# Four pieces of the first routed group moved into two full steps of the front

## The chip, the cores and the metric

The kernel runs on one core of a Trainium2 chip. The metric is the device time of one execution in microseconds (us). Before the change it is 202.11 us, the median of three runs (201.4 to 204.12).

## The reference

A decoder layer on x of shape (64, 64, 128) with a context of the same shape, all float32:

```python
x = x + attn(layernorm(x))      # sequences of 64 with blocks of 64: the sums over earlier blocks are
                                # empty, so what is left of attn is its projection bias
x = x + xattn(layernorm(x), ctx)   # q, k, v projections; softmax(q k / sqrt(128)) v per batch entry
logits = layernorm(x) @ router_w.T             # 32 experts
vals, idx = top_k(softmax(logits), 2)          # two experts for each of 4096 rows
x = x + sum over the two: val * (layernorm(x) @ expert_weights[idx])
```

## The kernel before, in words

The 4096 rows are 32 tiles of 128 rows, and four tiles are a quad (8 quads). Every engine has its own written-out instruction list, and semaphores order them against each other; nothing is planned by a scheduler, so the order in the file is the order on each engine.

**The front** is a software pipeline over `steps()` (line 294). Step i, 0 to 9, holds scores of quad i (p), softmax, values and router logits of quad i-1 (b), the choice of experts of quad i-2 (d) and the projection bias of quad i+1 (a). Steps 2 to 7 are full; step 8 holds quads 7 (b) and 6 (d) only, step 9 quad 7 (d) only. ScalarE's loop is at line 547, VectorE's at 828, TensorE's at 1096.

**Routing.** The rows of quads 0 to 6 are sent to their experts. Group 0 is tiles 0 to 11, group 1 tiles 12 to 27. VectorE works out a row number for each choice (`ridx`, L907), and POOL scatters the normalised rows `xn` (ScalarE, L570) with two indirect transfers a tile into a table in memory that has a region for each expert (L479). When a group is counted, VectorE builds a small table of the chunks that go beyond 128 rows an expert (`chunk_ends`, `chunk_tables`); TensorE transposes it (`table_rows`, L1067), VectorE writes it to SBUF (`table_to_sbuf`, L716), and SP reads addresses from it.

**Pieces.** The expert products of a group are cut into pieces of four chunks of 128 rows: 14 for group 0 (numbers 0 to 13), 16 for group 1 (14 to 29). `where(n)` tells whether a piece covers first chunks of four experts (one load, L411) or further chunks from the table (four loads, L418). A piece is loaded by SP into one of eight buffers (a load waits for the transposition of the piece eight before it), transposed by TensorE into a PSUM bank (`chunks_T`, L1078), copied to SBUF by VectorE (`dve_copy`, L822) or ScalarE (`act_copy`, L545), multiplied (`products`, L1092), evacuated by ScalarE and stored to memory by a transfer on ScalarE's queue (`put`, L536 and L539). Pieces 0 to 3 are woven into step 8, pieces 4 to 6 are begun in step 9, and the rest follows behind the loop in order of number. The second group's table is built in step 8 (VectorE) and transposed in step 9 (TensorE).

**The gathers.** POOL's list after the last scatter waits for the places of a group (`yidx`, end of `chunk_places`, L741) and for all stores of the group's pieces, and then fetches the products of each row, two gathers a tile (L490; the last quad of the routed rows by tiles, L496): 24 for group 0, then 32 for group 1. VectorE adds them, weighted, into x (`combine`, L814, and L995).

**The last quad** (quad 7) is not routed: TensorE multiplies it by all 32 experts (`dense_products`, L1204), and VectorE and ScalarE add the weighted results (L799, L803, L608).

```python
            for g in range(NGRP):
                pool.wait_ge(yidx_done, g + 1)
                for s in range(RING):
                    pool.wait_ge(y_out[s], stores_of(s, GROUP_PIECES[g][-1] + 1))
```

## Time and profile before

| | |
|---|---|
| median of three runs | 202.11 us (201.4 to 204.12) |
| the profiled execution's own time | 203.05 us |
| its span, first to last instruction | 201.3 us |
| mean granted clock of TensorE, share of full speed | 0.912 |
| busy: TensorE matmul / VectorE / ScalarE / POOL | 73% / 73% / 51% / 58% |
| scatters L479, 56 of them | 54.9 us busy |
| gathers L490 and L496, 48 and 8 of them | 49.2 us busy in L490 |
| POOL idle ahead of the first gather | 18.8 us |

The profile is one execution. Engines are named PE (TensorE matmul), PEld (its weight load), DVE (VectorE), ACT (ScalarE), POOL (GpSimd) and SP (SyncE); SPq and ACTq are the issue of transfers by those engines. A busy share is a mean over stages with different limits: the front and the gathers, for example, have different engines at work. POOL's instruction for an indirect transfer is only its issue; the data land later.

### The profile page before, as it was taken

The page shows a single profiled execution, that of the slowest core. Times are in us where ns is not written, and L with a number is a line of the kernel's source. Part 1 is how long each engine was busy: PE and PEld are TensorE (multiplying, and loading weights), DVE is VectorE, ACT ScalarE, POOL GpSimd, SP SyncE. Part 2 cuts the span into 40 slices and gives each one's busy share as a digit, 9 for nine tenths or more (in the row PEclk, how much of TensorE's full clock was granted, in tenths as well). Part 3 has the DMA queues.
Part 4 walks back from the last instruction along what each step waited for, and adds up shares of the span by engine and source line. Part 5 has one row for each costly group of instructions (what it writes and reads, how often), then busy time and mean ns, then how long its engine had stood idle before and what let it go on. Part 6 is the DMA issues. An engine that isn't in the chain of part 4 may idle for free.

```text
span 201.3 us, 4151 instructions
## 1 busy us (share of the span) xinstructions
PE 146.8 (73%) x1224; PEld 124.8 (62%) x1224; DVE 147.4 (73%) x648; ACT 103.0 (51%) x260; POOL 115.8 (58%) x134
## 2 busy tenths in 40 slices
PE   0897888887398788786999898868945989592000
PEld 0475565655276567686989797758935989591000
DVE  0986999997978989869667895243829799999410
ACT  2376678696357975733666557335531354433000
POOL 7000048777777777777500047777777777777710
PEclk9999999999859999998799999999996699969555
DMA  6699999951107751564788999987613132222610
GB/s 177 187 297 370 372 413 361 364 209 55 52 39 212 197 172 52 153 219 156 226 261 285 332 318 297 358 277 230 208 40 104 52 91 55 52 52 88 187 52 0
DMA packets 25494, 38.37 MB, mean 191 GB/s; under 512 B 3936, under 2 KB 11904, under 8 KB 25472
## 3 DMA queue, kind: packets, MB, share of 16 engines
q1 hardware_dynamic: 17232, 22.55, 34.4%
q0 software_dynamic: 3584, 7.35, 12.5%
q10 hardware_dynamic: 4656, 8.21, 11.0%
q8 instruction: 10, 0.16, 0.3%
q14 instruction: 12, 0.10, 0.2%
HBM read 20.27 MB, written 17.83 MB: 189 GB/s over the span
## 4 chain that ended last, share of the span: by engine, by line
PE 26%; POOL 22%; DVE 13%; ACT 12%; DMA 10%; issue 10%; SPq 1%; POOLq 1%; ACTq 0%; DVEq 0%
POOL yg L490 19%; DMA yg<-yrows,yidx 4%; PE pR L1188 4%; POOL yg L496 3%; PE pO L1130 3%; ACT scaled L583 3%; PE pN L1092 2%; PE pPT L1092 2%; PE pS L1138 2%; DMA xc<-xrows 2%; DMA yrows<-yc 2%; DMA pack_a<-in_pack_a 2%; PE pV L1167 2%; ACT xT L511 2%; ACT v L596 2%
## 5 line engine op out<-in xcount | busy, mean ns | idle before, releaser
L479 POOL DMA_INDIRECT xrows<-xn,ridx x56 | 54.9, 981 | 39.7 <-ACT xn L570 24.5
L490 POOL DMA_INDIRECT yg<-yrows,yidx x48 | 49.2, 1025 | 33.1 <-DMA yrows<-yc 18.8
L814 DVE SCALAR_TENSOR_TENSOR xres<-yg,gate,xres 128x128 f32<-128x128 f32 x48 | 13.7, 346 | 15.0 <-DMA yg<-yrows,yidx 14.7
L1092 PE MATMUL pPT<-W_all,xcT 128*128 128x128 f32 (+1 forms) x88 | 12.9, 293 | 1.7 <-ACT yc L536 1.6
L570 ACT ACTIVATE xn<-xres,nmr,rstd 128x128 f32<-128x128 f32 x32 | 13.1, 482 | 1.4 <-DVE nmr L894 1.3
L752 DVE BATCH_NORM_STATS2 stats<-xres 128x6 f32<-128x128 f32 x64 | 13.3, 278 | 0.2
L1092 PEld LDWEIGHTS pPT<-W_all,xcT 128*128 128x128 f32 x88 | 11.5, 204 | 2.6 <-issue 2.4
L803 DVE TENSOR_TENSOR xres<-xres,scaled_y 128x512 f32<-128x512 f32 x16 | 11.1, 693 | 2.6 <-ACT scaled_y L608 1.4
L1092 PE MATMUL pN<-W_all,xcT 128*128 (+1 forms) x72 | 9.9, 280 | 2.0 <-issue 1.3
L1092 PE MATMUL pV<-W_all,xcT 128*128 128x128 f32 (+1 forms) x80 | 10.9, 279 | 0.6 <-issue 0.6
L1204 PE MATMUL pO<-W_all,xnT 128*128 128x128 f32 x48 | 7.6, 309 | 5.0 <-DVE xres L799 5.0
L1110 PEld LDWEIGHTS pS<-ctxT,prep 128*64 128x64 f32 x128 | 4.8, 148 | 9.8 <-issue 6.1
L583 ACT ACTIVATE scaled<-pS,rstd 128x64 f32<-128x64 f32 x32 | 7.4, 315 | 6.6 <-PE pS L1138 6.6
L536 ACT ACTIVATE yc<-pPT 128x512 f32<-128x512 f32 x11 | 6.5, 594 | 7.8 <-PE pPT L1092 6.9
L1092 PEld LDWEIGHTS pN<-W_all,xcT 128*128 128x128 f32 x72 | 8.7, 191 | 2.8 <-issue 1.9
L1092 PEld LDWEIGHTS pV<-W_all,xcT 128*128 128x128 f32 x80 | 9.7, 191 | 1.2 <-issue 1.2
L1188 PE MATMUL pR<-prep,xnT 128*128 128x32 f32 x64 | 8.6, 278 | 2.5 <-ACT xnT L589 1.7
L1167 PE MATMUL pV<-pack_b,ctxT 128*128 128x128 f32 x64 | 10.3, 287 | 0.0
L1204 PEld LDWEIGHTS pO<-W_all,xnT 128*128 128x128 f32 x48 | 6.9, 221 | 5.3 <-DVE xres L799 5.2
L1188 PEld LDWEIGHTS pR<-prep,xnT 128*128 128x128 f32 x64 | 7.7, 191 | 3.7 <-ACT xnT L589 3.3
L1204 PE MATMUL pCK<-W_all,xnT 128*128 128x128 f32 x48 | 7.7, 311 | 2.6 <-DVE xres L799 2.6
L1105 PE MATMUL pCK<-ctxT,prep 128*128 128x512 f32 x16 | 9.2, 662 | 0.5 <-ACT prep L525 0.5
(186 smaller groups left out, 393.4 us busy)
## 6 DMA issues: line engine op xcount, KB each, us to landing
yrows<-yc ACTq DMA_DIRECT2D x30, 256.0 KB, 3.3
xrows<-zeros SPq DMA_DIRECT2D x2, 2048.0 KB, 19.6
xc<-xrows SPq DMA_DIRECT2D x16, 256.0 KB, 3.0
xc<-xrows SPq DMA_DIRECT2D x56, 64.0 KB
out<-xres SPq DMA_DIRECT2D x7, 256.0 KB
xrows<-xn,ridx POOLq DMA_INDIRECT x56
yg<-yrows,yidx POOLq DMA_INDIRECT x56, 2.8
ctxT<-in_ctx_T SPq DMA_DIRECT2D x3, 256.0 KB, 3.7
```

The lines of the kernel that those rows point to most:

```text
L479: pool.indirect_dma_start(xrows[g], bass.IndirectOffsetOnAxis(ap=ridx[:, t, k:k + 1], axis=0), xn[:, t, :], None).then_inc(scat[g], 16)
L490: pool.indirect_dma_start(yg[:, t, k, :], None, yrows[g], bass.IndirectOffsetOnAxis(ap=yidx[:, t, k:k + 1], axis=0)).then_inc(yg_in[q][k], 16)
L570: act.activation(xn[:, t, :], xres[:, t, :], ACT.Identity, bias=nmr[:, j:j + 1], scale=rstd[:, 1, i * TQ + j:i * TQ + j + 1]).then_inc(xn_ ...
L583: last = act.activation(scaled[:, j, :], sc_ps[:, j, :], ACT.Copy, scale=rstd[:, 0, t:t + 1])
L752: last = dve.bn_stats(stats[:, w, j, :], xres[:, q * TQ + j, :])
L803: last = dve.tensor_tensor(xres[:, tiles(ROUTED), :], xres[:, tiles(ROUTED), :], scaled_y[e // 2 % 2][:, :, :], ALU.add)
L814: last = dve.scalar_tensor_tensor(xres[:, t, :], yg[:, t, k, :], gate[:, t, k:k + 1], xres[:, t, :], ALU.mult, ALU.add)
L1092: last = pe.matmul(y_bank(n)[:, j * D:(j + 1) * D], xcT[n % 4][:, j * P:(j + 1) * P], W_all[:, ds(cols[j], D)], start=True, stop=True)
L1105: pe.matmul(pCK[:, :], wqk, ctxT[:, cols(p)], start=True, stop=True).then_inc(k_ps, 1)
L1167: last = pe.matmul(pV[:, j * D:(j + 1) * D], ctxT[:, t * P:(t + 1) * P], wvT, start=False, stop=j == TQ - 1)
L1188: last = pe.matmul(lg_ps[:, j, :], xnT[:, j * P:(j + 1) * P], r_T, start=True, stop=True)
L1204: last = pe.matmul(dense_bank(e)[:, j * D:(j + 1) * D], xnT[:, j * P:(j + 1) * P], W_all[:, e * D:(e + 1) * D], start=True, stop=True)
```

## The change

- `FRONT_PIECES` goes from 4 to 8. Pieces 0 to 3 (`EARLY`) are laid in the full steps 6 and 7, two a step: an A piece (0, 2), copied by ScalarE, and a B piece (1, 3), copied by VectorE. All four use the PSUM bank pXQ for their transposition and for their products.
- Step 8 holds pieces 4 to 7 where it held 0 to 3; step 9 finishes 7, transposes 8, 9 and 10 and does the products of 8.
- The second group's `chunk_ends` and `chunk_tables` leave step 8 and come behind the loop on VectorE, after copies 10 and 12; the table's transposition on TensorE comes behind piece 11's products. `row_shifts` and `row_shift_sums` of group 0 come ahead of them.
- `xn` of quad 7 leaves step 9 on ScalarE and comes behind `put(10)`; its transposition comes behind piece 13's products.
- Behind the loop VectorE's copies of group 1 are spread anew between the other work; copies 26 and 28 come ahead of `combine(0)`.
- Waits on banks are worked out by a helper (`last_before`) from the banks that pieces use.

The diff, cut to its core:

```diff
@@ -56,7 +56,10 @@
...
 GROUP_PIECES = [range(0, GROUP_START[1]), range(GROUP_START[1], ALL_PIECES)]
-FRONT_PIECES = 4
+EARLY_A = {6: 0, 7: 2}
+EARLY_B = {6: 1, 7: 3}
+EARLY = len(EARLY_A) + len(EARLY_B)
+FRONT_PIECES = EARLY + 4
 AHEAD = 3
@@ -343,6 +346,8 @@
...
         def by_vector(n):
+            if n in EARLY_A.values():
+                return False
             return n < FRONT_PIECES or n % 2 == 0
@@ -353,10 +358,18 @@
...
         def t_bank(n):
-            return [pXQ, pCK][n % 2] if n < FRONT_PIECES else [pXQ, pCK, pS, pO][n % 4]
+            if n < EARLY:
+                return pXQ
+            return [pCK, pXQ][n % 2] if n < FRONT_PIECES else [pCK, pXQ, pS, pO][n % 4]
         def y_bank(n):
+            if n < EARLY:
+                return pXQ
             return [pV, pPT][n % 2] if n < FRONT_PIECES else [pV, pPT, pN][n % 3]
...
+        def last_before(n, bank):
+            mine = bank(n)
+            return max([m for m in range(n) if bank(m) is mine], default=None)
@@ -560,20 +573,21 @@
...
                     act.activation(probT[:, :], pPT[:, :], ACT.Copy).then_inc(probT_done, 1)
+                if i in EARLY_A:
+                    act_copy(EARLY_A[i])
                 if i == NQ + 1:
-                    put(3)
-                    act_copy(5)
-                if d is not None:
+                    put(FRONT_PIECES - 1)
+                    act_copy(FRONT_PIECES + 1)
+                    put(FRONT_PIECES)
+                if d is not None and i <= NQ:
                     act.wait_ge(nmr_done, d + 1)
...
                 if i == NQ:
-                    put(0)
-                    put(1)
-                if i == NQ + 1:
-                    put(4)
+                    put(EARLY)
+                    put(EARLY + 1)
                 if p is not None:
@@ -584,6 +598,8 @@
...
                     add_proj_bias_T(a)
+                if i in EARLY_A:
+                    put(EARLY_A[i])
                 if b is not None:
@@ -596,8 +612,10 @@
...
                     norm_root(i + 1)
+                if i in EARLY_B:
+                    put(EARLY_B[i])
                 if i == NQ:
-                    put(2)
+                    put(EARLY + 2)
@@ -615,13 +633,19 @@
...
                 put(n)
-                if n == 6:
+                if n == FRONT_PIECES + 2:
+                    act.wait_ge(nmr_done, NQ)
+                    for j in range(TQ):
+                        t = ROUTED * TQ + j
+                        act.activation(xn[:, t, :], xres[:, t, :], ACT.Identity, bias=nmr[:, j:j + 1],
+                                       scale=rstd[:, 1, (NQ + 1) * TQ + j:(NQ + 1) * TQ + j + 1]).then_inc(xn_done, 1)
+                if n == 16:
                     act.wait_ge(lin_done, 1)
                     act.activation(lexp[:, tiles(ROUTED), :], lexp[:, tiles(ROUTED), :], ACT.Exp).then_inc(lexp_done, 1)
-                if n == 10:
+                if n == FRONT_PIECES + 6:
                     act.wait_ge(xn_last_ps, 1)
                     act.activation(xnT[:, :], pR[:, :], ACT.Copy).then_inc(xn_last_done, 1)
-                if n == 18:
+                if n == 25:
                     act.wait_ge(lin_done, 2)
@@ -841,6 +865,8 @@
...
                                       ALU.subtract).then_inc(sdiff_done, 1)
+                if i == NQ + 1:
+                    dve_copy(FRONT_PIECES)
                 if d is not None:
@@ -848,9 +874,7 @@
...
                 if i == NQ:
-                    dve_copy(0)
-                if i == NQ + 1:
-                    dve_copy(4)
+                    dve_copy(EARLY)
                 if d == GROUP_END[0] + 1:
@@ -906,7 +930,7 @@
...
                 if i == NQ:
-                    dve_copy(1)
+                    dve_copy(EARLY + 1)
                 if b is not None:
@@ -919,7 +943,8 @@
...
                 if i == NQ:
-                    dve_copy(2)
+                    dve_copy(EARLY + 2)
+                    dve_copy(EARLY + 3)
                 if d == GROUP_END[0]:
@@ -930,7 +955,7 @@
...
                     norm_stats(b, 1).then_inc(stat_done, 1)
-                if d is not None and d < ROUTED:
+                if d is not None and d < ROUTED - 1:
                     dve.wait_ge(osum_done, d + 1)
@@ -938,41 +963,38 @@
...
                     norm_aggr(i + 1)
-                if i == NQ:
-                    dve_copy(3)
+                if i in EARLY_B:
+                    dve_copy(EARLY_B[i])
                 if d == GROUP_END[0]:
...
                     chunk_tables(0)
-                if d == GROUP_END[1]:
-                    chunk_ends(1)
-                    chunk_tables(1)
...
-            dve_copy(6)
...
+            dve_copy(FRONT_PIECES + 2)
+            row_shifts(0)
+            row_shift_sums(0)
+            chunk_ends(1)
+            dve_copy(FRONT_PIECES + 4)
+            chunk_tables(1)
             table_to_sbuf(1)
-            dve_copy(8)
+            chunk_places(0)
+            dve_copy(14)
             gates(0, tiles(ROUTED))
-            dve_copy(10)
-            row_shifts(0)
+            dve_copy(16)
+            row_shifts(1)
+            dve_copy(18)
             gate_sums(0, tiles(ROUTED))
             expert_weights_last()
-            dve_copy(12)
-            row_shift_sums(0)
-            chunk_places(0)
-            dve_copy(14)
-            row_shifts(1)
+            dve_copy(20)
             row_shift_sums(1)
-            dve_copy(16)
+            dve_copy(22)
+            gates(1, slice(0, ROUTED * TQ))
+            dve_copy(24)
             chunk_places(1)
-            dve_copy(18)
-            gates(1, slice(0, ROUTED * TQ))
-            dve_copy(20)
-            dve_copy(22)
+            dve_copy(26)
+            dve_copy(28)
             gate_sums(1, slice(0, ROUTED * TQ))
-            dve_copy(24)
             dve.wait_ge(gate_done, 2)
             combine(0)
-            dve_copy(26)
-            dve_copy(28)
             combine(1)
@@ -1071,17 +1093,18 @@
...
                 pe.wait_ge(xc_in[buf], loads_of(n))
-                if n in (2, 3, 4, 5):
-                    wait_copied(pe, n - 2)
-                elif n >= 8:
-                    wait_copied(pe, n - 4)
+                if n < EARLY or n == EARLY + 1:
+                    wait(pe, yc_done, min(n, EARLY))
+                elif last_before(n, t_bank) is not None:
+                    wait_copied(pe, last_before(n, t_bank))
                 transposes(t_bank(n), xc[buf]).then_inc(xcT_ps, 1)
...
                 wait_copied(pe, n)
-                wait(pe, yc_done, n if n == FRONT_PIECES else n - 2 if n > FRONT_PIECES else n - 1)
+                if n >= EARLY and last_before(n, y_bank) is not None:
+                    pe.wait_ge(yc_done, last_before(n, y_bank) + 1)
                 if not further:
@@ -1094,11 +1117,11 @@
...
             for i, p, b, d, a in steps():
+                if i == min([*EARLY_A, *EARLY_B]):
+                    pe.wait_ge(wex_in, 16)
                 if i == NQ:
-                    pe.wait_ge(wex_in, 16)
                     pe.wait_ge(kT_done, NQ)
-                    chunks_T(0)
-                    chunks_T(1)
+                    chunks_T(EARLY)
                 if p is not None:
@@ -1117,10 +1140,14 @@
...
                     transposes(pPT, prob).then_inc(probT_ps, 1)
+                if i == NQ:
+                    chunks_T(EARLY + 1)
+                if i in EARLY_A:
+                    chunks_T(EARLY_A[i])
                 if d is not None and d < ROUTED:
...
                 if i == NQ:
-                    products(0)
+                    products(EARLY)
                 if b is not None:
@@ -1139,25 +1166,25 @@
...
                 if i == NQ:
-                    chunks_T(2)
-                    products(1)
+                    chunks_T(EARLY + 2)
+                    products(EARLY + 1)
                 if i == NQ + 1:
...
                     pe.wait_ge(xnT_done, NQ)
-                    products(3)
+                    products(FRONT_PIECES - 1)
                     for n in range(FRONT_PIECES, FRONT_PIECES + AHEAD):
                         chunks_T(n)
-                    products(4)
-                    pe.wait_ge(pick_done, ROUTED)
-                    table_rows(1, None)
+                    products(FRONT_PIECES)
                 if p is not None:
...
                               start=True, stop=False)
+                if i in EARLY_A:
+                    products(EARLY_A[i])
                 if b is not None:
@@ -1169,9 +1196,11 @@
...
                     value_tiles((0, 1))
+                if i in EARLY_B:
+                    chunks_T(EARLY_B[i])
                 if i == NQ:
-                    chunks_T(3)
-                    products(2)
+                    chunks_T(EARLY + 3)
+                    products(EARLY + 2)
                 if d == GROUP_END[0]:
@@ -1189,6 +1218,8 @@
...
                     value_tiles((2, 3)).then_inc(v_ps, 1)
+                if i in EARLY_B:
+                    products(EARLY_B[i])
             def transposes_last():
@@ -1209,7 +1240,10 @@
...
                 products(n)
-                if n == 9:
+                if n == FRONT_PIECES + 3:
+                    pe.wait_ge(pick_done, ROUTED)
+                    table_rows(1, None)
+                if n == FRONT_PIECES + 5:
                     transposes_last()
```

## Rows read from the trace of the kernel before

**Rows 1.** The page, chain that ended last, shares of the span by line.

```profile
POOL yg L490 19%; DMA yg<-yrows,yidx 4%; PE pR L1188 4%; POOL yg L496 3%; PE pO L1130 3%; ACT scaled L583 3%; PE pN L1092 2%; PE pPT L1092 2%; PE pS L1138 2%; DMA xc<-xrows 2%; DMA yrows<-yc 2%; DMA pack_a<-in_pack_a 2%; PE pV L1167 2%; ACT xT L511 2%; ACT v L596 2%
```

**Rows 2.** POOL timeline: start, us, engine, line, operation, count, [idle before <-releaser].

```profile
89.42 0.95 POOL L479 DMA_INDIRECT xrows<-xn,ridx  x1 [0.30 <-issue]
...
98.25 0.96 POOL L479 DMA_INDIRECT xrows<-xn,ridx  x1 [0.30 <-issue]
118.03 1.72 POOL L490 DMA_INDIRECT yg<-yrows,yidx  x1 [18.82 <-DMA yrows<-yc]
...
149.49 0.94 POOL L490 DMA_INDIRECT yg<-yrows,yidx  x1 [0.30 <-issue]
```

**Rows 3.** ScalarE timeline, steps 6 and 9 and the pieces.

```profile
68.30 0.93 ACT L583 ACTIVATE scaled<-pS,rstd 128x64 f32<-128x64 f32 x4 [0.34 <-PE pS L1138]
...
101.55 0.60 ACT L536 ACTIVATE yc<-pV 128x512 f32<-128x512 f32 x1 [0.46 <-ACT yc L536]
...
112.11 0.33 ACTq L539 DMA_DIRECT2D yrows<-yc  x1
...
140.64 0.33 ACTq L539 DMA_DIRECT2D yrows<-yc  x1
```

**Rows 4.** TensorE timeline, steps 8 and 9 and the pieces.

```profile
82.81 0.66 PE L1015 MATMUL pPT<-ident,prob 128*128 128x128 f32 x4 [0.97 <-ACT prob L552]
...
90.32 1.05 PE L1188 MATMUL pR<-prep,xnT 128*128 128x32 f32 x8 [0.38 <-DVE cnt L676]
92.95 1.15 PE L1092 MATMUL pPT<-W_all,xcT 128*128 x8 [1.58 <-ACT yc L536]
...
99.42 0.60 PE L1015 MATMUL pXQ<-ident,xc 128*128 128x128 f32 x4
99.86 1.06 PE L1092 MATMUL pV<-W_all,xcT 128*128 128x128 f32 x8
100.75 0.60 PE L1015 MATMUL pCK<-ident,xc 128*128 128x128 f32 x4
```

**Rows 5.** Busy by microsecond: length, PE, PEld, DVE, ACT, POOL, granted clock, DMA, GB/s.

```profile
95.00:96.00 1.00, 1.00 (x7) 1.00 (x6) 1.00 (x8) 0.50 (x1) 0.69 (x2) 0.50 0.63 55
```

**Rows 6.** VectorE timeline, steps 8 and 9, pieces and tail.

```profile
85.39 0.17 DVE L907 CAST ridx<-row_all 128x8 int32<-128x8 f32 x1
...
92.12 0.17 DVE L681 TENSOR_SCALAR cnt_i<-cnt 128x32 int32<-128x32 f32 x1
...
94.57 0.16 DVE L700 TENSOR_TENSOR ctab<-cact_row,cshift 128x1 f32<-128x1 f32 x1
...
95.03 0.68 DVE L822 COPY xcT<-pXQ 128x512 f32<-128x512 f32 x1
...
97.23 0.16 DVE L894 SCALAR_TENSOR_TENSOR nmr<-mv,rstd 128x4 f32<-128x4 f32 x1
...
103.54 0.95 DVE L706 TENSOR_TENSOR pick_all<-hot,shift 128x768 f32<-128x768 bf16 x1
...
107.06 0.94 DVE L711 TENSOR_REDUCE rshift<-pick_all 128x24 f32<-128x768 f32 x1
...
133.30 1.17 DVE L814 SCALAR_TENSOR_TENSOR xres<-yg,gate,xres 128x128 f32<-128x128 f32 x4 [5.00 <-DMA yg<-yrows,yidx]
...
184.66 2.38 DVE L814 SCALAR_TENSOR_TENSOR xres<-yg,gate,xres 128x128 f32<-128x128 f32 x8
...
193.71 0.35 DVE L995 SCALAR_TENSOR_TENSOR xres<-yg,gate,xres 128x128 f32<-128x128 f32 x1 [1.19 <-DMA yg<-yrows,yidx]
```

**Rows 7.** SP's issue timeline, loads of group 1 from the table.

```profile
101.44 1.91 SPq L418 DMA_DIRECT2D xc<-xrows  x4
...
126.85 1.94 SPq L418 DMA_DIRECT2D xc<-xrows  x4
```

**Rows 8.** Transfers issued at 112.0 to 112.5: count, KB, us to landing.

```profile
yrows<-yc ACTq DMA_DIRECT2D x1, 256.0 KB, 5.1
```

**Rows 9.** All 30 stores of L539.

```profile
DMA to landing us min/median/max: 2.1/3.3/5.8
```

## What is predicted

> **What bounds the kernel now.** I read the chain of waits first. It is a mixture in the front, but its largest single part, 19% of the span, is the train of gathers on POOL [rows 1]. The timeline of POOL comes next. POOL scatters without a break until 99.2 us (98.25 + 0.96), then stands still for 18.82 us until stores of expert outputs have landed, starts its first gather at 118.03 and from there only gathers; group 1's gathers start at 149.49, 31.46 us after the first [rows 2]. So after 118.03 the time is a train of 56 gathers with a short tail, and the question is when the train may start. Three things must be there: the scatters issued (99.2), the places of group 0's rows (written by VectorE), and the stores of all 14 pieces of group 0. The last of these is piece 13: its store is issued at 112.11 [rows 3], lands 5.1 us later [rows 8], and POOL starts 0.8 us after that. The gap is therefore the front of pieces 4 to 13, and that is what the change attacks. The VectorE rows of the tail show that nothing else binds there: the last full combine ends at 187.04, and the last addition, at 193.71, waits 1.19 for its gather [rows 6].
>
> **The two front steps with a pair of pieces each.** The step's loop closes over ScalarE. Added per step are one 512-wide copy (0.6 long, the next instruction starts 0.5 later) and two evacuations with their store: 0.60, and 0.46 until the store is issued and the next may start, 1.05 in all [rows 3]. The first copy finds the 0.34 that ScalarE waits for the scores [rows 3]; the two evacuations find nothing, since the first stands ahead of xnT and the second ahead of the next exponentials, both on the loop. In step 6 that is 0.5 + 2 x 1.05 - 0.34 = 2.3; in step 7, which adds no projection bias, about 1.9: together 4.2. The other engines hide beneath it: TensorE gets 2 x (0.44 + 0.89) = 2.7 a step [rows 4], VectorE one copy. From below it would be nothing, if all of it fell into waits; from above everything would be serial, 2 x (0.44 + 0.6 + 0.9 + 1.05) = 6 a step, 12 in all. I take 4.2, as the 0.34 is the only wait that the rows of ScalarE offer. The four stores, 256 KB each, go out beside POOL's scatter some 15 us earlier than now; their issue is inside the 1.05. SP has loaded these pieces long before, and each early transposition frees a load buffer, so pieces 8 to 13 load earlier, which hides.
>
> **POOL's queue past these steps.** POOL takes quad 6 at 89.42 [rows 2]; its row numbers, written at 85.4 to 85.6 [rows 6], come at 89.8. The scatter ends some 0.4 us later. That would delay group 1's loads, but those now wait for something later still (below), so I cost it at nothing.
>
> **Steps 8 and 9.** Step 8 weaves in four pieces as before, so its length stays (the sum of counts that it drops for quad 6, one short VectorE instruction, is nothing beside the wait for the chunks behind it). Logits of quad 7 go from 90.32 [rows 4] to 94.5. Piece 7's products follow without the 1.58 us wait for a bank [rows 4], and piece 8 is transposed by 96.8. Then VectorE sets the pace: copy 8, four maxima, norm and index work, 2.36 + 0.4 (95.03 to 97.39, and the maxima between 94.6 and 95.03); copy 10, 0.6; row shifts and their sums, 0.97 each; chunk ends and tables, 2.6 (92.12 to 94.73), with copy 12 inside, 0.6 [rows 6]. That is 8.5, so the second group's table is ready at 105.3.
>
> **The wait that the change adds.** TensorE's table transposition now stands behind piece 11's products. At 0.44 + 0.89 a piece these end near 102.6, so TensorE waits about 2.7 us, and queued behind it are the products of pieces 12 and 13, their evacuations, and the whole gather train. Then 0.2 for the table, 2 x 0.89 for the products and 0.6 for the evacuation [rows 3, 4]: issue at 107.9 with a full clock. The moved xn of the last quad (four pieces of 0.4 on ScalarE; POOL does not scatter this quad, so no queue waits for it), the exponentials, the last transposition and the places of group 0 (2.4 us, until about 108.2) lie in or beside this wait and cost nothing; without it, xn would cost its 1.6.
>
> **TensorE's clock.** After the 1.58 us wait ahead of 92.95 the granted clock was 0.50 a microsecond or two later, the 1.2 GHz level [rows 4, 5]; that loss goes from step 9. But the 2.7 us wait is longer, and in step 8 the wait of 0.97 for the exponentials [rows 4] grows to some 1.6, as the second transposition that stood ahead of it (0.44) now comes behind, and a store more stands ahead on ScalarE. At half clock the two products cost up to 1.8 more; between 0 and that I take 1.2, as the one shorter wait among the rows was followed by the low level. For step 8 I take 0.5, less than even odds of about 1.2. Piece 13's store is then issued at 109.6, 2.5 earlier than 112.11.
>
> **Landing of that store.** It took 5.1 with loads of group 1 streaming beside it [rows 8]; stores range from 2.1 to 5.8 with a median of 3.3 [rows 9]. The loads start later now, so I take 3.8. With the same 0.8 the train starts at 114.2 instead of 118.03: 3.8 us sooner. The Trainium skill, "DMA: Bandwidth & Descriptors", section "Anatomy of one DMA", gives a fit of about 2.0 us plus bytes over 436 GB/s, for transfers that GpSimd issues; as an estimate that is 2.6 us for 256 KB, and the sum by it would be 5.0 us instead of 3.8. The 5.1 of this store disagrees with it, the shortest row does not.
>
> **Behind the start.** Group 1's stores must have landed by 114.2 + 31.5 = 145.7. Its loads wait for the table in SBUF: the first table-driven load goes from 101.44 to about 106.7 (0.4 for transposition and copy of the table and an assumed 1.0 for reading addresses), and with the stream's own 27.35 us (101.44 to 128.79) [rows 7] the last is issued at 134.1. A landing of 3.3 (taken from the stores' median), transposition 0.4, copy 0.6, products 0.9, evacuation 0.6 and again 3.3 give 143.2: 2.5 us to spare, because copies 26 and 28 no longer stand behind a combine that waited 5.00 us for gathers [rows 6]. Combines 0 and 1 then run from about 137 and dense work from 141, as now; VectorE's slack of some 4 us at the end covers the 3.8.
>
> **Sum.** 3.8 us. The profiled execution took 203.05 (span 201.3), 0.94 above the median of the runs shown: 199.2 on its own scale, 198.3 on the median's. A measurement here tells about 2%, 4.0 us, from no change, so this lies just inside.
>
> **Rivals.** (1) A clean hand-over: no low clock and a landing of 2.7, between the shortest and the median. The train starts at 107.9 + 2.7 + 0.8 = 111.4, 6.6 sooner: 195.5. For it: the low clock came in only some places, and the shortest landing is 2.1; against it: TensorE's wait is certain by the sum. The fit of the Trainium skill's page named above points to this one. (2) The transfers of group 1 take over as the bound: if the 11.85 us from the last load's issue (128.79) to the last store's (140.64) [rows 3, 7] stay as they are, the last load at 134.1 means a last store that lands near 149.2, and group 1's gathers start where they do now: no change, 202. Against it: a 5.00 us wait in that stretch goes. (3) Slower: the pairs do not overlap with the front. Place: steps 6 and 7; price: up to 12 instead of 4.2, 7.9 more, so that rows, tables and train all come later: 202.1 - 3.8 + 7.9 = 206.2. It decides from 8.0 in all (no gain), and from 12 it is 2% slower. Against it: ScalarE's spacing above, and that two steps of 11 are near the 10.1 us that POOL needs for a quad (8 x 1.26, by 89.42 and 98.25, seven scatters apart). (4) The pieces laid early do not shorten the rest, as VectorE's table work takes their place as the bound entirely: it is in the sum; with a landing of 5.1 and both clock losses in full (1.8 and 1.2) the train starts at 116.8, and the gain is 1.2 us: 200.9.
>
> **Chances.** Forecast 0.50 (2.3 to 5.5 sooner, a third of it beyond 4.0); rival 1 0.23; rivals 2 and 4 0.19; rival 3 0.08. Faster by over 2%: 0.23 + 0.17 = 0.40; slower by over 2%: 0.06; within: 0.54. The range takes in rival 1 and most of 2, 194.8 to 202.0; the likeliest case's own range is 196.6 to 199.8.
>
> **What would show it.** Right: steps 6 and 7 of some 11 us, TensorE waiting 2 to 3 us for the table ahead of piece 12, the first gather near 114, no gap ahead of the 25th, the tail as before. Wrong: a gap on POOL ahead of group 1's gathers (rival 2), a scatter that ends beyond 103 (rival 3), a first gather before 112 (rival 1), or VectorE without waits up to the end.

## The result, and the profile after

The changed kernel takes 199.03 us (median of four runs, 198.74 to 203.59), the kernel before beside it 202.37 (201.4 to 204.12). The ratio is 0.986, 95% interval 0.983 to 0.989: 1.1 to 1.7% faster, less than the 2% that the prediction took as its bound. A second set on one chip gave 0.988 (0.984 to 0.993). The forecast was 198.3, range 194.8 to 202.0. The profiled execution took 198.97 (span 197.2). Some executions are disturbed and longer, one of the four here (203.59) and below the traced ones of e2 (204.1), e4 (201.97), e6 (202.29) and e9 (199.18): the ratios leave such runs out, the medians do not, and of these four traces only distances within the trace are used.

**POOL** of the changed kernel: start, length, engine, line, transfer, and the idle time ahead of it with what ended it. The rows are quad 6's first scatter, the last scatter, the first gather, the 24th, the 25th (the first of group 1) and the last.

```profile
89.45 0.96 POOL L492 DMA_INDIRECT xrows<-xn,ridx  x1 [0.31 <-ACT xn L586]
...
98.28 0.96 POOL L492 DMA_INDIRECT xrows<-xn,ridx  x1 [0.30 <-issue]
113.61 0.98 POOL L503 DMA_INDIRECT yg<-yrows,yidx  x1 [14.37 <-DMA yrows<-yc]
...
143.80 0.94 POOL L503 DMA_INDIRECT yg<-yrows,yidx  x1 [0.30 <-issue]
145.90 0.94 POOL L503 DMA_INDIRECT yg<-yrows,yidx  x1 [1.16 <-issue]
...
186.81 0.94 POOL L509 DMA_INDIRECT yg<-yrows,yidx  x1 [0.31 <-issue]
```

The scatter ends where it did, and the gathers start 4.42 sooner than the 118.03 of [rows 2]. But ahead of the 25th POOL stands 1.16 where every other gather of the train has some 0.30. In the kernel before that gather had no such gap. So 0.86 of the head start is given back: the 25th comes 3.59 before its 149.49. The profile names no releaser for this gap ("issue"), and POOL's list allows two: the places of group 1 and the stores of its pieces. The places were written 15 us earlier; the last store, issued at 141.45, landed 3.6 us later, 0.85 ahead of the gather:

```profile
130.40 0.18 DVE L765 CAST yidx<-yidx_f 128x32 int32<-128x32 f32 x1
```

```profile
yrows<-yc ACTq DMA_DIRECT2D x1, 256.0 KB, 3.6
```

So it was the stores.

**ScalarE**: the exponentials of steps 6, 7 and 8, the store of piece 13, and the last store of group 1.

```profile
64.11 0.82 ACT L565 ACTIVATE prob<-sdiff 64x256 f32<-64x256 f32 x2
74.89 0.84 ACT L565 ACTIVATE prob<-sdiff 64x256 f32<-64x256 f32 x2 [0.46 <-ACT yc L549]
85.48 0.84 ACT L565 ACTIVATE prob<-sdiff 64x256 f32<-64x256 f32 x2 [0.46 <-ACT yc L549]
...
108.00 0.33 ACTq L552 DMA_DIRECT2D yrows<-yc  x1
...
141.45 0.36 ACTq L552 DMA_DIRECT2D yrows<-yc  x1
```

Steps 6 and 7 now last 10.78 and 10.59, against 8.81 and 8.87 before: 3.7 more. From the exponential of step 8 to the store of piece 13 it was 30.18 (81.93 to the 112.11 of [rows 3]) and is 22.52. That is 7.66 less for 3.7 paid. The last store of group 1 goes out 0.81 *later* than before, although all of group 0 is earlier.

**TensorE's** waits from step 8 to group 1, and the table on **VectorE** and the first and last table-driven load on **SP** (the last is the first of four, which end at 130.65):

```profile
86.38 0.66 PE L1037 MATMUL pPT<-ident,prob 128*128 128x128 f32 x4 [1.56 <-ACT prob L565]
93.91 1.05 PE L1217 MATMUL pR<-prep,xnT 128*128 128x32 f32 x8 [0.37 <-DVE cnt L700]
104.95 0.21 PE L1089 MATMUL pR<-ident,ctab 32*1 32x32 f32 x2 [2.07 <-issue]
111.31 1.12 PE L1037 MATMUL pO<-ident,xc 128*128 128x128 f32 x4 [3.29 <-DMA xc<-xrows]
```

```profile
104.69 0.16 DVE L724 TENSOR_TENSOR ctab<-cact_row,cshift 128x1 f32<-128x1 f32 x1
105.20 0.21 DVE L740 CAST ctab_i<-pR 1x64 int32<-1x64 f32 x1 [0.35 <-PE pR L1089]
```

```profile
105.92 0.34 SPq L431 DMA_DIRECT2D xc<-xrows  x1
...
128.74 0.33 SPq L431 DMA_DIRECT2D xc<-xrows  x1
```

The table's transposition waits 2.07 for VectorE. SP's own waits show that the table holds the loads back:

```profile
SPq L426 <- DVE ctab_i L740: 4.4, 1, 4.4
```

In the kernel before SP does not wait for group 1's table: it goes on when the last scatter has landed. After piece 13 TensorE has only two more transpositions to do (xn and piece 14) and then waits 3.29 for the load of piece 15, the first from the table. Busy time by windows of 5 us (behind the engines come the granted clock, PEclk, the DMA share and GB/s):

```profile
core 0: us, PE busy (x) PEld busy (x) DVE busy (x) ACT busy (x) POOL busy (x), PEclk, DMA share, GB/s
85.00:90.00 5.00, 3.62 (x35) 3.39 (x36) 4.03 (x22) 3.58 (x9) 3.77 (x5) 1.00 0.73 214
...
105.00:110.00 5.00, 3.02 (x26) 2.72 (x25) 3.44 (x18) 1.39 (x3) 0.00 (x0) 1.00 0.62 161
110.00:115.00 5.00, 3.57 (x15) 2.81 (x16) 1.30 (x2) 0.60 (x1) 1.09 (x2) 0.61 0.86 266
115.00:120.00 5.00, 5.00 (x34) 5.00 (x34) 1.22 (x2) 2.36 (x5) 4.08 (x4) 0.71 0.79 228
120.00:125.00 5.00, 4.99 (x45) 4.79 (x44) 3.56 (x9) 3.48 (x7) 3.78 (x5) 1.00 0.98 300
```

The clock stays full behind the 1.56 and the 2.07 wait and drops at the end of the 3.29 wait, on group 1's first pieces (0.50, the 1.2 GHz level, from 112 to 117): 34 matmuls fill the window 115 to 120, 45 the next one at the full clock.

### The profile page after: what moved, and what is told of

It is laid out like the page before. It is cut to its first block, busy times and chain, and to the rows that moved or that the text cites. A ratio compares the mean times of both kernels' runs of the same rounds, so it can differ in the third digit from the quotient of the medians.

```text
span 197.2 us, 4144 instructions
## 1 busy us (share of the span) xinstructions
PE 143.4 (73%) x1224; PEld 122.7 (62%) x1224; DVE 147.5 (75%) x647; ACT 102.4 (52%) x260; POOL 115.3 (58%) x134
## 3 DMA queue, kind: packets, MB, share of 16 engines
q1 hardware_dynamic: 17232, 22.55, 35.6%
## 4 chain that ended last, share of the span: by engine, by line
PE 34%; POOL 16%; ACT 16%; issue 11%; DMA 9%; DVE 7%; ACTq 2%; SPq 1%; POOLq 1%
POOL yg L503 13%; DMA xc<-xrows 5%; PE pR L1217 4%; POOL yg L509 4%; PE pV L1115 4%; PE pO L1157 3%; ACT yc L549 3%; PE pPT L1115 3%; ACT scaled L597 3%; PE pN L1115 2%; PE pS L1165 2%; PE pPT L1037 2%; ACT v L612 2%; DMA pack_a<-in_pack_a 2%; PE pXQ L1037 2%
## 5 line engine op out<-in xcount | busy, mean ns | idle before, releaser
L503 POOL DMA_INDIRECT yg<-yrows,yidx x48 | 48.4, 1008 | 29.6 <-issue 15.2
L846 DVE COPY xcT<-pCK 128x512 f32<-128x512 f32 x8 | 5.5, 687 | 9.4 <-PE pCK L1037 6.6
L586 ACT ACTIVATE xn<-xres,nmr,rstd 128x128 f32<-128x128 f32 x28 | 11.5, 484 | 0.0
L1115 PE MATMUL pV<-W_all,xcT 128*128 128x128 f32 (+1 forms) x72 | 10.4, 289 | 0.6 <-issue 0.6
L1115 PE MATMUL pN<-W_all,xcT 128*128 128x128 f32 (+1 forms) x64 | 9.5, 296 | 1.3 <-ACT xcT L558 1.3
L1115 PEld LDWEIGHTS pV<-W_all,xcT 128*128 128x128 f32 x72 | 9.2, 201 | 1.1 <-issue 1.1
L1115 PE MATMUL pPT<-W_all,xcT 128*128 128x128 f32 (+1 forms) x72 | 9.7, 278 | 0.0
L509 POOL DMA_INDIRECT yg<-yrows,yidx x8 | 8.1, 1014 | 2.4 <-issue 2.4
L1037 PE MATMUL pPT<-ident,prob 128*128 128x128 f32 x32 | 5.7, 305 | 5.0 <-ACT prob L565 5.0
L1235 PE MATMUL pCK<-W_all,xnT 128*128 128x128 f32 x48 | 6.7, 284 | 3.1 <-DVE xres L823 3.1
L1115 PEld LDWEIGHTS pPT<-W_all,xcT 128*128 128x128 f32 x72 | 8.7, 192 | 0.3 <-issue 0.3
```

Of the source, the lines that this page charges most:

```text
L503: pool.indirect_dma_start(yg[:, t, k, :], None, yrows[g], bass.IndirectOffsetOnAxis(ap=yidx[:, t, k:k + 1], axis=0)).then_inc(yg_in[q][k], 16)
L509: pool.indirect_dma_start(yg[:, t, k, :], None, yrows[1], bass.IndirectOffsetOnAxis(ap=yidx[:, t, k:k + 1], axis=0)).then_inc(yg_last[j][k ...
L586: act.activation(xn[:, t, :], xres[:, t, :], ACT.Identity, bias=nmr[:, j:j + 1], scale=rstd[:, 1, i * TQ + j:i * TQ + j + 1]).then_inc(xn_ ...
L1037: last = pe.transpose(dst[:, j * P:(j + 1) * P], src[:, j, :], ident[:, :])
L1115: last = pe.matmul(y_bank(n)[:, j * D:(j + 1) * D], xcT[n % 4][:, j * P:(j + 1) * P], W_all[:, ds(cols[j], D)], start=True, stop=True)
```

## The experiments

Four theories are at stake. **Hand-over** (the prediction's sum): the time follows the first gather, that is, the store of piece 13. **Two ends**: the 25th gather, from which the rest takes about the same time in every kernel, comes at the later of the first gather plus some 30.5 and the issue of group 1's last store plus some 4.4. **Pairs or moves**: whether the pieces in steps 6 and 7, or the moves of table and xn, bring the gain. **Tail or loads**: whether ScalarE or the loads set group 1's last store. The executions of one kernel differ by up to 2.3 us in when the front reaches the exponential of step 6 (64.11 and 66.40 in two of the changed kernel), so the column "8 to 13" counts from step 8's exponential to the store of piece 13.

| run | median us | ratio to before (95%) | 8 to 13 | first gather | first load | last store | gap ahead of the 25th |
|---|---|---|---|---|---|---|---|
| before | 202.37 | | 30.18 | 118.03 | 101.44 | 140.64 | 0.30 |
| changed | 199.03 | 0.986 (0.983 to 0.989) | 22.52 | 113.61 | 105.92 | 141.45 | 1.16 |
| e1_copies_alone | 201.40 | 0.997 (0.994 to 1.001) | 30.09 | 117.81 | 103.28 | 141.19 | 0.30 |
| e2_one_pair | 200.76 | 0.989 (0.984 to 0.995) | 26.36 | 115.67 | 107.57 | 146.12 | 4.15 |
| e3_tables_first | 198.92 | 0.983 (0.978 to 0.989) | 21.87 | 112.73 | 104.59 | 141.06 | 2.01 |
| e4_combine_back | 200.67 | 0.991 (0.988 to 0.994) | 23.95 | 114.96 | 107.34 | 145.41 | 3.94 |
| e5_pairs_only | 198.03 | 0.983 (0.977 to 0.988) | 23.24 | 113.77 | 101.70 | 139.60 | 0.30 |
| e6_moves_only | 200.08 | 0.988 (0.983 to 0.993) | 27.65 | 115.94 | 107.94 | 146.04 | 4.29 |
| e7_exp_early | 199.71 | 0.987 (0.982 to 0.992) | 22.56 | 112.94 | 105.81 | 141.53 | 2.26 |
| e8_together | 196.86 | 0.975 (0.969 to 0.980) | 21.39 | 113.10 | 104.62 | 139.67 | 0.32 |
| e9_xn_late | 196.86 | 0.973 (0.968 to 0.977) | 21.23 | 111.22 | 101.47 | 142.93 | 5.45 |
| e10_xn_late_tail | 196.51 | 0.973 (0.969 to 0.978) | 21.21 | 111.89 | 102.57 | 138.37 | 0.30 |
| e11_table_late | 199.81 | 0.988 (0.982 to 0.993) | 22.55 | 113.47 | 106.64 | 143.20 | 3.25 |
| e12_change_again | 199.74 | 0.988 (0.984 to 0.993) | 22.55 | 115.47 | 108.63 | 144.57 | 2.10 |

"First load" is SP's first table-driven load of group 1, and the last two columns are the issue of group 1's last store and POOL's idle time ahead of the 25th gather. Within "8 to 13" the traces of e2 and e4 have some 3 us at the half clock (85 to 88 and 107 to 109), which the changed kernel's has not.

### The copies ahead of the combines

e1 makes this one edit in the kernel before, e4 takes it out of the changed one (with the exponential that combine 0 needs behind piece 22).

```diff
@@ e1, against the kernel before; e4 puts the copies behind combine(0) again @@
             dve_copy(24)
+            dve_copy(26)
+            dve_copy(28)
             dve.wait_ge(gate_done, 2)
             combine(0)
-            dve_copy(26)
-            dve_copy(28)
```

> The kernel before with one part of the change alone: copies 26 and 28 of VectorE ahead of combine 0. Theory (the start of the gather train sets the end, and group 1's stores had 4 us to spare before the change): the first gather stays near 118, group 1's last store is issued 1 to 3 us earlier, and the time stays within 0.3 us of before. Rival (the gain of 3.3 us comes from the copies ahead of the combines): some 2 us or more faster than before.

> The changed kernel with combine 0 ahead of copies 26 and 28 again, and the exponential that it needs moved from behind piece 25's store to behind piece 22's. Theory (after the change group 1's stores have nothing to spare: the 25th gather waits 0.86 for them): combine 0 takes VectorE before the copies, but its gathers (the first 16) are issued by 133, so it waits some us for them; group 1's last store moves 1 to 4 us later, and the time is 1 to 3 us above the full change. Rival (group 1's stores are still hidden): within 0.3 us of the full change.

Alone the early copies change nothing that can be measured (0.997, interval across 1): with a first gather at 117.81 the gathers bind and group 1 has time. On one point the theory missed: the last store does not go out 1 to 3 us earlier but 0.55 later (141.19), as the scatter landed later in this trace (the load that waits for it goes out at 102.09, not 100.52) and the table's loads began 1.84 later. Without the early copies the change keeps some two thirds of its gain by the ratios (0.991 instead of 0.986 to 0.988; the intervals overlap): copies 26 and 28 then run at 138.54 and 139.14, the last store goes out 30.45 after the first gather instead of 27.84, and a gap of 3.94 opens. (TensorE is at the half clock from 140 to 143 in this trace, and how much of the lateness that makes is not shown.) What held them up was not a wait for gathers, as the theory had it: the sums of gates ahead of combine 0 waited 1.52 for ScalarE's exponential, and the combine itself took 2.38 without a wait. So the place of the copies seems to matter only once the train starts early.

### Pairs or moves

e2 has one pair, in step 6; the list behind the front follows by the count of pieces.

```diff
-EARLY_A = {6: 0, 7: 2}
-EARLY_B = {6: 1, 7: 3}
+EARLY_A = {6: 0}
+EARLY_B = {6: 1}
```

> The changed kernel with only the first pair: pieces 0 and 1 in step 6, nothing in step 7, the other places shifted with it. Theory (behind the loop VectorE's way to the second group's table sets the pace, so TensorE's waits of 2.07 us there eats what the second pair saves): step 7 goes back from 10.6 to 8.9, the table comes some 1.7 earlier (103.2 instead of 104.9), TensorE no longer waits for it, piece 13's store is issued 0.5 to 1.5 earlier than 108.0, and the time is 0.5 to 1.5 us below that of the full change. Rival (TensorE's pieces set the pace, each early piece is worth its 1.33 us): 2.7 more behind the loop against 1.7 saved, the first gather about 1 later, 199.5 to 200.5.

The gain over the change that the theory gave one pair did not come; its ratio, 0.989, is if anything above the change's. Step 7 is back at 8.8, which saves 1.8, but two pieces return behind step 8. "8 to 13" is 3.84 longer than the change's; how much of that is the pieces and how much the half clock in this trace is not shown.

e5 keeps pairs and copies, and puts table and xn back; e6 takes the pairs out and keeps the rest.

```diff
@@ e5, VectorE @@
+                if d == GROUP_END[1]:
+                    chunk_ends(1)
+                    chunk_tables(1)
...
             dve_copy(FRONT_PIECES + 2)
+            table_to_sbuf(1)
             row_shifts(0)
             row_shift_sums(0)
-            chunk_ends(1)
             dve_copy(FRONT_PIECES + 4)
-            chunk_tables(1)
-            table_to_sbuf(1)
             chunk_places(0)
...
@@ e5, TensorE; xn of quad 7 likewise back between copy 9 and put 8 @@
                     products(FRONT_PIECES)
+                    pe.wait_ge(pick_done, ROUTED)
+                    table_rows(1, None)
...
@@ e6 @@
-EARLY_A = {6: 0, 7: 2}
-EARLY_B = {6: 1, 7: 3}
+EARLY_A = {}
+EARLY_B = {}
```

> The changed kernel with the table's chain back in step 8 (VectorE) and behind the products of piece 8 (TensorE), and the last quad's xn back between copy 9 and the put of piece 8; the pairs and the early copies stay. It tells the pairs from the moves of table and xn. Theory: the four pieces laid in pairs are what brings the store of piece 13 forward; the late table only makes room and costs TensorE its wait of 2.07 us ahead of piece 12. With the table early that wait is gone (table near 97 to 98), the loads of group 1 start near 101 instead of 105.92, but the last quad's scatter and the copies behind it stand 1 to 1.3 later: store of piece 13 near 107.5 to 108.5, first gather 113 to 114.5, time 198 to 200, within 1 us of the change. Rival: the moves of table and xn carry half of the gain; then the scatter's last instruction ends above 99.5, the store of piece 13 goes out at 109.5 or later, and the time is 200.5 to 201.5.

> The changed kernel without the pairs (no piece of the first group in steps 6 and 7, front of four pieces), with the table, xn and copies 26 and 28 where the change has them, counted from the front's end. Theory: without the pairs four pieces of some 2.6 us each come back behind the front, 3.7 us less is spent in steps 6 and 7, and xn and table late let the last quad's scatter end 1.2 sooner, which does not reach the store of piece 13, because the copies and products of pieces 4 to 13 stand back to back: store of piece 13 111 to 112, first gather 117 to 118, time 201 to 202.5 (within 1 us of the kernel before). Rival (the moves are half of the gain): store of piece 13 near 110, time 200 to 200.8.

Of e5 the timelines of POOL (first and 25th gather), SP (first and last table-driven load) and ScalarE (store of piece 13, last store of group 1), and the windows:

```profile
113.77 0.98 POOL L503 DMA_INDIRECT yg<-yrows,yidx  x1 [14.27 <-DMA yrows<-yc]
...
144.11 0.94 POOL L503 DMA_INDIRECT yg<-yrows,yidx  x1 [0.30 <-issue]
```

```profile
101.70 0.34 SPq L431 DMA_DIRECT2D xc<-xrows  x1
...
125.63 0.33 SPq L431 DMA_DIRECT2D xc<-xrows  x1
```

```profile
108.94 0.33 ACTq L552 DMA_DIRECT2D yrows<-yc  x1
...
139.60 0.33 ACTq L552 DMA_DIRECT2D yrows<-yc  x1
```

```profile
110.00:115.00 5.00, 4.45 (x36) 3.89 (x34) 2.15 (x3) 2.17 (x4) 0.98 (x1) 1.00 0.96 321
115.00:120.00 5.00, 3.88 (x31) 3.28 (x30) 3.25 (x9) 2.59 (x5) 3.91 (x4) 1.00 0.97 291
```

The first gather stands as in the changed kernel (113.77 to 113.61) and the scatter ends at 99.5 (98.54 + 0.96), but SP no longer waits for the table, the loads begin 4.2 sooner, TensorE waits for them 0.52 at most up to 116 and keeps the full clock, the last store is 1.85 sooner, and there is no gap. Of the 4.2 only 1.74 is left at the end of the loads (128.91 against 130.65), as the stream takes 27.21 instead of 24.73. The theory's 198 to 200 held. The pairs with the early copies, which alone gave nothing (e1), make all of the change's gain.

Of e6 the theory fell and its rival's 200 to 200.8 came: the moves *without* the pairs are worth about as much (0.988). The saving is there in "8 to 13", 27.65 for 30.18. Part of what left is visible: the 1.58 us wait and the stretch at the half clock behind it [rows 4, 5] are gone (the clock of e6 is full from 84 to 113), and xn no longer stands between copy 9 and put 8. So the two halves do not add, by the ratios either (1.7% and 1.2%, and 1.2 to 1.4% for both). Net of the 3.7 in steps 6 and 7, "8 to 13" gains 3.2 by the pairs, 2.5 by the moves, and 4.0 by both: the moves seem to clear a stretch that the pairs clear as well. (The 2.5 comes from e6's single trace.)

### The table and the xn, each by itself

e3 puts the table ahead of group 0's row shifts on VectorE. e11 has the table as late as the change, and xn back in step 9. e9 has the table as early as e5, and xn last of all, behind the put of piece 13.

```diff
@@ e3, VectorE, behind the loop @@
             dve_copy(FRONT_PIECES + 2)
-            row_shifts(0)
-            row_shift_sums(0)
             chunk_ends(1)
...
             table_to_sbuf(1)
+            row_shifts(0)
+            row_shift_sums(0)
...
@@ e11, ScalarE, step 9: xn of quad 7 ahead of put 8 @@
-                if d is not None and i <= NQ:
+                if d is not None:
...
@@ e9, against e5: xn left out of step 9, and behind put 13 @@
-                if d is not None:
+                if d is not None and i <= NQ:
...
+                if n == GROUP_START[1] - 1:
+                    act.wait_ge(nmr_done, NQ)
...
@@ e9, TensorE: its transposes behind piece 15's products @@
-                if n == FRONT_PIECES + 5:
-                    transposes_last()
...
+                if n == 15:
+                    transposes_last()
```

> The changed kernel with the second group's table ahead of the row shifts of group 0 on VectorE (1.95 us of work goes behind it). Theory (the table's wait is on the path of both group 0's last stores and group 1's loads): the table is ready near 102.9 instead of 104.85, the first table-driven load of group 1 near 104 instead of 105.9, piece 13's store 0.6 to 1 earlier (then ScalarE binds it, with xn of the last quad ahead of copy 13), the time 0.6 to 1.9 us below the full change. Rival (the wait for the table is hidden, since the landing of the stores and group 1's transfers set the end): within 0.3 us of the full change.

> The changed kernel with the last quad's xn back between copy 9 and the put of piece 8, and the table late as the change has it. Theory: the late table is what costs the change its last microsecond, since it holds back the loads of group 1 (first at 105.5 to 106.5), TensorE then waits for them some 3 us and runs the next pieces at the half clock; the xn fits into the wait for the table, so the store of piece 13 comes at 108 to 109.5, the last store at 141 to 142.5, and the time is 199 to 200, 1 to 2 us over the kernel with the table early. Rival (the late xn is what costs): the time is that of the pairs alone, 198 or less.

> The kernel with pairs and copies, the table early (as before the change), and the last quad's xn behind the put of piece 13 (its transposes behind the products of piece 15). With it the table's and xn's moves are told apart. Theory (the later of two ends decides the 25th gather: the first gather plus 30.3, or group 1's last store plus 4.5): the store of piece 13 comes at 106.5 to 107.5 instead of 108.94 and the first gather at 111.8 to 113, but the loads still begin at 101.7 and the last store stays at 139.2 to 140, so a gap of 0.5 to 1.5 opens ahead of the 25th gather (144 as with the pairs only) and the time falls by no more than 0.7 us, to 197.3 to 198. Rival (the hand-over to the gathers alone sets the time, as in the prediction's sum): no gap, and the whole 1.5 to 2 us arrive, 196 to 196.5.

> The changed kernel itself once more, beside these on the same chip, so that differences of 1 us stand on runs taken together. Theory and rival alike: 198.7 to 199.5, the loads of group 1 first at 105.5 to 106.5, and a stretch at the half clock behind TensorE's wait for them.

e3: table in SBUF at 103.87 and the first gather 0.9 sooner than the change's, but the last store (141.06) hardly moves, so a gap of 2.01 eats it: 145.37 for the 25th, 0.5 better than the change. The 0.6 to 1.9 us of its theory are not shown: 198.92 to 199.03, and 0.983 to 0.986 with intervals that overlap. The change again (e12) is 199.74, a little above what was expected. e11 takes what the change takes (199.81 to 199.74 on the same chip), so where the table is late, xn early costs nothing that can be measured. Its loads, its last store, its gap and its windows:

```profile
106.64 0.87 SPq L431 DMA_DIRECT2D xc<-xrows  x2
```

```profile
143.20 0.33 ACTq L552 DMA_DIRECT2D yrows<-yc  x1
```

```profile
147.55 0.94 POOL L503 DMA_INDIRECT yg<-yrows,yidx  x1 [3.25 <-issue]
```

```profile
110.00:115.00 5.00, 2.80 (x12) 2.27 (x13) 1.03 (x3) 0.60 (x1) 1.23 (x2) 0.67 0.78 237
115.00:120.00 5.00, 5.00 (x32) 5.00 (x31) 1.55 (x2) 2.28 (x4) 4.09 (x4) 0.65 0.76 220
```

This is the changed kernel's pattern again: late loads, TensorE out of work (3.30 at 112.03), the half clock, a late last store, a gap of 3.25; against e5, from which only the place of the table tells it apart, the last store is 3.60 later. e9 is 196.86 where the change beside it takes 199.74; their intervals do not touch, nor do those of e9 and the first set of the change. So with the table early xn pays when it goes late: 1.2 us by the medians against e5, 2 by the ratios, more than the 0.7 that the theory allowed. On that point the theory fell and the hand-over reading is nearer. The 196 to 196.5 of its rival was not quite reached.

### ScalarE's tail, and all together

e7 moves only group 1's exponential. e8 puts `chunk_ends(1)` into step 8, the rest of the table ahead of the row shifts and its rows behind piece 10's products, xn behind put 13, the exponential behind piece 21 and the sums of gates ahead of copy 28. e10 is e9 with the exponential behind piece 21 and the sums of gates ahead of copy 28.

```diff
@@ e7; in e8 and e10 too @@
-                if n == 25:
+                if n == 21:
                     act.wait_ge(lin_done, 2)
...
@@ e8 and e10, VectorE @@
-            dve_copy(28)
             gate_sums(1, slice(0, ROUTED * TQ))
+            dve_copy(28)
```

> The changed kernel with the exponential of the second group behind the store of piece 21, where ScalarE waits for the loads, instead of behind that of piece 25, where it works without a break. It tests what holds the 25th gather (1.16 us gap ahead of it at 145.90, where the others have 0.30). Theory: ScalarE's unbroken tail from 133.77 to the last store at 141.45 sets it; 0.97 us taken out of it brings the last store to 140.4 to 140.7, the gap ahead of the 25th gather to 0.3 to 0.5, and the time down by 0.6 to 0.9 us (198.1 to 198.5). Rival: the landing of the table's loads sets the last stores; then the last store stays within 0.3 of 141.45, the gap near 1, and the time within 0.3 us of the change.

> All that the first runs pointed to in one kernel: the changed kernel with the pieces' ends in step 8 where VectorE idles 1.3 us, the table's chain ahead of VectorE's row shifts and of copy 13, its rows behind the products of piece 10, the last quad's xn behind the put of piece 13, and the second group's exponential behind the store of piece 21. Theory (two limits in turn: the store of piece 13, and then group 1's last stores): store of piece 13 near 105.5, first gather 111 to 111.6, first load of group 1 near 103, last store near 138.5 to 139.5, 25th gather 143.3 to 144, time 196 to 196.8, some 2.5 us below the change. Rival: the loads' rate sets group 1's end whatever goes before: last store 141 or later, a gap of 2 us or more ahead of the 25th gather, time 198 to 199.

> The kernel of the run before (table early, xn behind the put of piece 13) with the second group's exponential behind the store of piece 21 and its sums of gates ahead of copy 28. Theory: with the loads begun at 101.7 the stores of group 1 are near ScalarE's own pace at the end, so 0.97 us less in it brings the last store to 138.4 to 139 and the 25th gather to 143 to 143.5: 196.3 to 197.3, some 0.7 us below the run before. Rival (the loads' landing sets group 1's end whatever ScalarE does, as the earlier exponential alone showed with late loads): within 0.3 us of the run before.

e7's theory fell. The exponential leaves the tail (it ran at 128.59), and the last store stays, as the rival had it; the gap, though, is 2.26 where the rival had 1, as the first gather is 0.67 sooner here:

```profile
135.67 0.66 PE L1037 MATMUL pXQ<-ident,xc 128*128 128x128 f32 x4 [0.78 <-DMA xc<-xrows]
```

```profile
141.53 0.33 ACTq L552 DMA_DIRECT2D yrows<-yc  x1
```

```profile
146.47 0.97 POOL L503 DMA_INDIRECT yg<-yrows,yidx  x1 [2.26 <-issue]
```

TensorE now waits for the next load instead, so loads and ScalarE are about level there and taking 0.97 from one shows the other. What does fit is a distance: from the end of SP's last table-driven issue to the last store it is 10.8 in the change (130.65 to 141.45), 10.7 in e5 (128.91 to 139.60), 10.6 in e7, 10.0 in e11, 9.9 in e10, against 11.85 before [rows 3, 7]; in e1, which is the kernel before with the early copies, it is 10.9. Group 1's end moves with the end of its load stream. The traces of e2, e4, e6 and e9 have more, 12.0 to 14.3; they alone have a second stretch of 3 to 7 us at the half clock between 130 and 144 us.

e10, e8 and e9 are the fastest (196.51, 196.86 and 196.86); the traces of e8 and e10 have no gap. In e10:

```profile
111.89 0.98 POOL L503 DMA_INDIRECT yg<-yrows,yidx  x1 [11.92 <-DMA yrows<-yc]
...
142.62 0.94 POOL L503 DMA_INDIRECT yg<-yrows,yidx  x1 [0.30 <-issue]
```

```profile
110.00:115.00 5.00, 3.71 (x34) 3.72 (x35) 2.08 (x3) 1.67 (x3) 2.50 (x3) 1.00 0.83 242
115.00:120.00 5.00, 3.81 (x35) 3.62 (x34) 2.55 (x8) 2.49 (x6) 3.77 (x5) 1.00 0.94 278
```

e8's theory of 196 to 196.8 was all but reached, its rival's 198 to 199 did not come. Between e9 and e10 there are 0.35 us and the same ratio: the tail is not shown to matter, and the trace of e9 can't settle it: its gap of 5.45 comes with TensorE at the half clock from 130 to 137. By the ratios e10 and e9 are 1.3 to 1.6% below the change's two sets and 2.7% below the kernel before.

The two-ends reading holds in all 14 profiles. Where the gap is 0.30, first to 25th gather takes 30.2 to 31.5; where it is over 1, the 25th starts 3.7 to 4.9 after the last store's issue. From the 25th gather to the last addition it is 42.9 to 44.2 throughout.

## Why the prediction was right, and where it was not

**The steps.** 4.2 more in steps 6 and 7; 3.7 came (1.97 and 1.72). The reading of ScalarE's loop was right to half a microsecond, and rival 3 (no overlap) did not come.

**POOL's scatter** was to end 0.4 later; it ends 0.03 later. Nothing hung on it.

**Steps 8 and 9.** Logits of quad 7 at 94.5 and table at 105.3; 93.91 and 104.85 came. TensorE's wait of 2.7 is 2.07. All of it is about half a microsecond early, as the steps were.

**The clock: a term mis-sized.** The store was to be issued at 107.9 with a full clock and 109.6 with 1.7 for losses behind the 1.6 and the 2.7 wait. Both waits came, 1.56 and 2.07, the clock stayed at 1.00 behind both, and the store was issued at 108.00. The inference from the one wait of 1.58 [rows 4, 5] did not carry. The half level came elsewhere, behind the 3.29 wait for loads, which the prediction does not have.

**The landing: a term mis-sized the other way.** 3.8 and 0.8 were taken; the store landed after 4.7, and from its issue to the first gather it is 5.61 instead of 4.6. Later loads did not make for a quicker store: e3, e7, e11 and e12 have 4.75 to 5.05, e5 and e10 with their early loads 4.83 and 4.47. But another execution of this very kernel (e12) has 4.76, so most of the 1.0 is the spread from one execution to the next, which the single 5.1 of [rows 8] does not tell either. The fit of the Trainium skill, "DMA: Bandwidth & Descriptors", section "Anatomy of one DMA", which is for transfers that GpSimd issues, gives 2.6 us for 256 KB, as an estimate; the trace, with its 4.7, does not bear it out for this store, which ScalarE issued beside a stream of loads.

**The first gather** was forecast for 114.2 and came at 113.61: near, because two errors of opposite sign (1.7 too much for the clock, 1.0 too little from issue to gather) largely cancel; without losses the store was forecast for 107.9 and came at 108.00. The mechanism was right, and that the sum came so near was luck.

**Behind the start: the step that failed.** Group 1 was to have 2.5 to spare. The loads began at 105.92 and ended at 130.65, better than the 106.7 and 134.1 of the prediction. But from there to the last store it took 10.8, not the 5.8 that the terms (landing 3.3, transposition, copy, products, evacuation) add up to, and 4.45 more to the gather where 3.3 stood for the landing: it landed after 3.6, and the 0.85 from there to the gather was left out, though the sum for group 0 has it. A single piece's latency was summed where a queue of pieces stands, on a ScalarE that works without a break from 133.77. Rival 2 had taken 11.85 for this, from [rows 3, 7]; its price was near the truth and only its end of the load stream was too late. So rival 2 is there in part: its gap, the sign named for it, is 0.86.

**The late table was costed only at TensorE's wait**; the later loads were seen, but taken to fit into the 2.5 to spare. Its real price is downstream: SP's loads of group 1, TensorE without work, half a clock, the last store. By the medians it is 1.8 where the table alone differs (e5 against e11) and 1.0 against the change (198.03 to 199.03), in both cases with intervals that overlap; clear of them is the 2.9 from e12 to e9, which has the table early and xn behind put 13. How much of it the half clock alone makes is open: no run took it away with late loads.

**The sum.** First gather 4.42 sooner, less 0.86 for the gap and a little on the way (3.59 at the 25th), and 0.82 from a shorter tail (43.40 from the 25th gather to the last addition, against 44.22): 4.41 at the last addition and 4.08 in the profiled executions' own times (203.05 to 198.97). 3.8 was forecast. The medians moved 3.3. The tail's 0.82 has no place in the prediction: 0.52 of it lies between the 25th and the last gather (41.43 before, 40.91 now; nine of these 32 gathers took more than 1.1 us before, seven now), the rest behind the last. Among the changed kernel and its variants the whole tail runs from 42.94 to 43.87, so a difference of this size can be spread; what makes a gather long no run shows. Rival 3's price is 7.8 (12 less 4.2), not 7.9; nothing hung on it. The chance of 0.54 for "within 2%" was on the case that came; rival 1's clean hand-over at 195.5 is not far from what e10 reaches, by a store issued sooner (21.21 instead of 22.52 from step 8's exponential) and not by a quick landing.

## What to carry to other kernels

When a hand-over is brought forward, work out the *next* group's end from the trace as a queue (last load issued to last store issued, 10 to 11 us here), not as one item's latency: of the 8.85 us from group 1's last store to its first gather [rows 2, 3] some 4.4 were landing and start, so the slack was 4.4, and a gain of 4.42 with a last store 0.81 later was more than that. A small table that addresses a load stream belongs ahead of the moment at which the loads could otherwise start (here the landing of the scatter), even where the engine that builds it is the pace maker, while work that only the last stage needs (the last quad's xn here) can wait until that engine is idle. And measure two halves of an edit separately before adding them: 3.2 and 2.5 made 4.0 here.

## What the runs showed of the hardware

TensorE's clock did not follow the length of the last wait alone: 1.56, 2.07 (changed kernel) and 1.57 (e5) kept the full clock, while 1.58 [rows 4, 5], 2.74 (e3, at 110.15) and 3.29 were followed by the half level. It held in the changed kernel from 112 to 117 us, and in e11 over much the same stretch behind 3.30. Stores of 256 KB that a gather waits for took 4.2 to 5.9 us from issue to the first gather (e4 and the kernel before), with loads beside them that began 2.1 to 10.7 us ahead of the store's issue.
